# Attention projection and first feed-forward product in plain float, second stage four steps deep

### What does this kernel compute?

```python
# end of layer 0
out = jnp.einsum('bhnd,bhde->bhne', q, context) * d_inv
out = out.transpose(0, 2, 1, 3).reshape(Bx, N, Cx)
out = out @ proj_w.T + proj_b
x = out.transpose(0, 2, 1).reshape(Bx, Cx, Hx, Wx) + x
# layer 1
qkv = conv1x1(W_qkv, x)                      # scores come from the Gram matrix of x
spatial_weights = conv1x1(W_ff2, gelu(conv1x1(W_ff1, x)))
out_f = irfft2(rfft2(x) * rfft2(spatial_weights))
out_f = conv1x1(W_proj_f, out_f)
return x + out_s * gate_s + out_f * gate_f
```

### What does the change do?

The weights of the projection and of the first feed-forward product are kept whole, and each product is one matmul in plain float on unrounded data. The subtractions and the rounding that made the parts are gone, with their semaphores and buffers. The first feed-forward product moves from lag 4 to lag 3, and what follows it one step earlier as well, so that the stage is four steps deep instead of five.

```diff
-WHOLE = ["q0", "k0", "v0", "q1", "k1", "proj_s", "ff2", "gate_sf", "v1"]
-SPLIT = ["gate_fs", "proj0", "ff1", "proj_f"]
+WHOLE = ["q0", "k0", "v0", "q1", "k1", "proj_s", "ff2", "gate_sf", "v1", "proj0", "ff1"]
+SPLIT = ["gate_fs", "proj_f"]
...
# TensorE
             def turn_out(t):
                 done(pe, divided, t)
-                done(pe, out_low_done, t, 1)
+                done(pe, out_done, t, 1)
...
             def project(t):
-                done(pe, out_low_done, t)
+                done(pe, out_done, t)
                 done(pe, x1_done, t, 1)
-                mm_split(bank[:, 3, :], (high("proj0"), low("proj0")), (rounded(out_high(t)), rounded(out_low(t)))
-                         ).then_inc(projected, 1)
+                mm(bank[:, 3, :], weight("proj0"), flat(out_high(t)), start=True, stop=True).then_inc(projected, 1)
...
             def make_ff1(t):
-                x1_low_made(pe, t)
+                done(pe, x1_done, t)
                 done(pe, gelu_done, t, 1)
-                mm_split(bank[:, 5, :], (high("ff1"), low("ff1")), (rounded(x1_high(t)), rounded(x1_low(t)))
-                         ).then_inc(ff1_made, 1)
+                mm(bank[:, 5, :], weight("ff1"), flat(x1_out(t)), start=True, stop=True).then_inc(ff1_made, 1)
...
-            skewed([(0, read_out), (1, turn_out), (2, project), (3, turn_x1), (4, make_ff1), (5, add_gram), (5, make_s)])
+            skewed([(0, read_out), (1, turn_out), (2, project), (3, turn_x1), (3, make_ff1), (4, add_gram), (4, make_s)])
...
# ScalarE
-                op(rounded(out_high(t)), bank[:, 2, :], ACT.Copy).then_inc(out_done, 1)
-            def round_x1(t):
-                done(act, x1_done, t)
-                done(act, ff1_made, t, 2)
-                op(rounded(x1_high(t)), flat(x1_out(t)), ACT.Copy).then_inc(x1_high_done, 1)
+                op(flat(out_high(t)), bank[:, 2, :], ACT.Copy).then_inc(out_done, 1)
...
-            skewed([(1, copy_out), (3, copy_x1_t), (5, before_last(keep_s)), (4, make_gelu), (2, round_x1)])
+            skewed([(1, copy_out), (3, copy_x1_t), (4, before_last(keep_s)), (3, make_gelu)])
...
# VectorE
             def add_x(t):
                 done(dve, projected, t)
-                done(dve, x1_low_done, t, 2)
+                done(dve, ff1_made, t, 2)
...
-            def cut_out(t):
-                done(dve, out_done, t)
-                done(dve, projected, t, 2)
-                v.tensor_tensor(rounded(out_low(t)), bank[:, 2, :], rounded(out_high(t)).bitcast(F32), ALU.subtract
-                                ).then_inc(out_low_done, 1)
...
-            def cut_last_x1():
-                done(dve, x1_high_done, STEPS - 1)
-                v.tensor_tensor(rounded(x1_low(STEPS - 1)), flat(x1_out(STEPS - 1)),
-                                rounded(x1_high(STEPS - 1)).bitcast(F32), ALU.subtract).then_inc(last_x1_low_done, 1)
...
-            skewed([(0, divide), (1, cut_out), (2, add_x), (3, at_end(cut_last_x1)), (3, pair_x), (3, cut_gram),
-                    (4, at_end(clear_edges)), (5, pair_s)])
+            skewed([(0, divide), (2, add_x), (3, pair_x), (3, cut_gram), (4, at_end(clear_edges)), (4, pair_s)])
...
# GpSimd
-            def cut_x1(t):
-                done(pool, x1_high_done, t)
-                done(pool, ff1_made, t, 4)
-                g.tensor_tensor(rounded(x1_low(t)), flat(x1_out(t)), rounded(x1_high(t)).bitcast(F32), ALU.subtract
-                                ).then_inc(x1_low_done, 1)
...
-            skewed([(3, before_last(cut_x1)), (4, odd_x), (6, odd_s)])
+            skewed([(4, odd_x), (5, odd_s)])
```

More of the change, by code:

```diff
@@ L259, in gram_parts, with gelu @@
         def gram_parts(t): return 0 + 2 * (t % 2)
-        def out_low(t): return (5, 10)[t % 2]
         def out_high(t): return 6 + t % 2
-        def x1_high(t): return 18 + t % 2
         def x1_out(t): return 20 + t % 2
-        def x1_low(t): return 32 + t % 4
         def out_t(t): return 24 + t % 2
-        def gelu(t): return 30 + t % 2
+        def gelu(t): return 32 + t % 2
         def turned_x1(t): return (11, 13, 12, 14)[t % 4]
@@ L381, in conv_seq_kernel @@
         turned = stage("turned")
-        out_done, out_low_done = stage("out_done"), stage("out_low_done")
-        x1_high_done, x1_low_done = stage("x1_high_done"), stage("x1_low_done")
-        last_x1_low_done = stage("last_x1_low_done")
+        out_done = stage("out_done")
         gram_high_done, gram_low_done = stage("gram_high_done"), stage("gram_low_done")
@@ L482, in s_pair_read @@
                 done(eng, even_s_done, t // 2)
[L484 to L488, removed]
         def all_done(eng, s):
```

### Where does the old version spend its time?

The page is one execution under the profiler, slowest core; times in us unless marked ns, Lnnn a source line. Parts: engine busy times, 40 slices in busy tenths (PEclk is TensorE's granted clock), DMA queues, the critical chain, the costliest instruction groups (busy, mean ns, idle before and its releaser), DMA issues.

```text
span 812.0 us, 15868 instructions; the slowest of 8 cores (805.0 to 812.0 us)
## 1 busy us (share of the span) xinstructions
PE 720.9 (89%) x4447; PEld 584.1 (72%) x4447; DVE 628.2 (77%) x893; ACT 449.0 (55%) x1032; POOL 370.1 (46%) x320
## 2 busy tenths in 40 slices
PE   2689999999789999997899999999888888888775
PEld 2678888898579998986799999997444444444443
DVE  5868999995268777874555566555999999999995
ACT  2446666676346666664455555555655455546443
POOL 1000100110025545553255455554287877879786
PEclk9898999999889999999899999999999999999999
DMA  8992333332445555540100000001232332332123
GB/s 187 220 251 79 95 92 103 105 93 70 138 119 175 175 176 176 157 144 27 53 1 2 1 1 1 2 1 56 88 104 79 118 116 79 119 115 91 53 78 105
DMA packets 57012, 78.06 MB, mean 96 GB/s; under 512 B 5848, under 2 KB 24032, under 8 KB 56928
## 3 DMA queue, kind: packets, MB, share of 16 engines
q1 hardware_dynamic: 52256, 68.65, 27.9%
q0 software_dynamic: 4672, 8.39, 4.2%
HBM read 51.86 MB, written 25.17 MB: 95 GB/s over the span
## 4 chain that ended last, share of the span: by engine, by line
PE 66%; DVE 19%; issue 12%; ACT 1%; DMA 1%; DVEq 0%; POOL 0%; ACTq 0%; SPq 0%; POOLq 0%
DVE ring L1117 14%; PE bank L779 7%; PE bank L635 4%; PE bank L693 4%; PE bank L657 3%; PE bank L637 3%; PE bank L670 3%; PE bank L768 3%; PE bank L760 3%; PE bank L746 3%; PE bank L664 3%; PE bank L789 3%; PE bank L788 3%; PE bank L593 3%; PE bank L595 2%
## 5 line engine op out<-in xcount | busy, mean ns | idle before, releaser
L1117 DVE SCALAR_TENSOR_TENSOR ring<-plane_a,taps,ring 128x1024 f32<-128x1024 f32 x112 | 198.9, 1786 | 6.2 <-ACT ring L1015 2.3
L1130 DVE SCALAR_TENSOR_TENSOR ring<-plane_a,taps,ring 128x1024 f32<-128x1024 f32 x105 | 132.8, 1278 | 5.8 <-PE bank L637 3.4
L1414 POOL TENSOR_TENSOR ring_r<-ring,ring_r 128x512 fp32r<-128x512 f32 x31 | 39.9, 1288 | 115.7 <-ACT ring_r L942 115.7
L1406 POOL DMA_DIRECT2D ring_r<-in_patches x32 | 16.9, 534 | 162.1 <-PE bank L637 162.1
L1456 POOL TENSOR_TENSOR ring<-ring 128x512 f32<-128x512 f32 x31 | 58.5, 1886 | 35.7 <-ACT ring L1040 31.8
L1465 POOL TENSOR_TENSOR ring<-ring 128x512 f32<-128x512 f32 x31 | 66.7, 2155 | 16.5 <-DVE ring L1369 16.5
L593 PE MATMUL bank<-ring_r,weights_high 128*128 128x512 f32 x128 | 62.5, 489 | 10.8 <-DVE ring L1369 9.4
L1333 DVE TENSOR_TENSOR ring<-ring,bank 128x260 f32<-128x260 f32 x128 | 45.8, 421 | 33.2 <-ACT ring L993 33.2
L1444 POOL TENSOR_TENSOR ring<-ring 128x260 f32<-128x260 f32 x32 | 23.6, 737 | 95.5 <-DVE ring L1333 95.5
L779 PE MATMUL bank<-ring,squares 128*128 128x260 f32 x256 | 62.9, 389 | 1.4 <-DVE ring L1333 1.4
L1459 POOL TENSOR_TENSOR ring<-ring 128x512 f32<-128x512 f32 x31 | 60.8, 1963 | 6.6 <-POOL ring L1456 6.6
(11 more groups left out here) (172 smaller groups left out, 1948.1 us busy)
## 6 DMA issues: line engine op xcount, KB each, us to landing
ring<-x_scratch SPq DMA_DIRECT2D x64, 256.0 KB, 2.9
ring_r<-in_patches POOLq DMA_DIRECT2D x32, 256.0 KB, 3.0
q_scratch<-ring SPq DMA_DIRECT2D x32, 256.0 KB, 2.0
ring<-q_scratch SPq DMA_DIRECT2D x32, 256.0 KB, 3.1
ring<-in_x SPq DMA_DIRECT2D x32, 256.0 KB, 3.8
x_scratch<-ring SPq DMA_DIRECT2D x32, 256.0 KB, 2.5
out<-ring SPq DMA_DIRECT2D x32, 256.0 KB, 3.0
plane_a<-in_x SPq DMA_DIRECT2D x14, 512.0 KB, 10.2
```

The source lines that it names most:

```text
L1117: ins = v.scalar_tensor_tensor(out=eight(slots), in0=tap_rows(t // 2, own[m]), scalar=taps[:, own[m]:own[m] + 1], in1=eight(slots if m els ...
L1130: v.scalar_tensor_tensor(out=eight(parts(n)), in0=tap_rows(n, own[m]), scalar=taps0[:, own[m]:own[m] + 1], in1=eight(parts(n) if m else se ...
```

### How fast was the old version?

| | |
|---|---|
| time, median of 3 runs | 814.67 us (814.22 to 815.21) |
| profiled execution | 813.53 us, span of its slowest core (core 1) 812.0 us |
| spans of the eight cores | 805.0 to 812.0 us |
| PE busy | 720.9 us (89%) |
| DVE busy | 628.2 us (77%) |
| ACT busy | 449.0 us (55%) |
| POOL busy | 370.1 us (46%) |
| chain that ended last | PE 66%, DVE 19%, issue 12% |

### What happened to the run time?

The kernel needs nearly the same time, 0.29% more.

The changed kernel takes 817.14 us (median of 11 runs, 814.56 to 819.09), the kernel before, in 11 runs beside it, 814.54 us. The ratio is 1.0029, 95% interval 1.0016 to 1.0042: slower by 0.3%, some 2.4 us by the ratio and 2.6 by the medians. Some executions of any of these kernels are slow as a whole, with the cores of a die at a lower granted clock (one of the 11 of the kernel before, at 844.47 us): the ratios leave them out, the medians do not.

A forecast was written before the change was run, and what follows sets the result against it. The prediction took TensorE to bound the second stage. Full iterations +10.2, filling -2.3 and draining -4.0 us summed to +3.9, taken as +4.3 for the third stage's clock: 819.0 us, between 816.0 and 822.5.

The forecast's parts named there:

- TensorE bounds the stage: Second stage: TensorE busy the whole steady window, others 10 to 16 of 20 us, so their removed work is off the path.
- A plain product costs 0.14 us more than one in parts: TensorE, second stage: 0.85 us for a plain product against about 0.71 in parts, twice a step, +0.28 us.
- The wait of every second step: Second-stage step: an estimated 0.08 us of its 4.65 is waits for VectorE, which the shorter list removes.
- 28 full iterations cost 135.8 us where 27 cost 125.6: Second stage's full iterations: the step grows from 4.65 to 4.85 us, with one more full iteration, +10.2 us.
- The filling gives back 2.3 us: Second stage's start: one part-full iteration of about 3.5 us goes, some 1.2 us of dearer or earlier products come.
- The draining gives back 4.0 us: Second stage's end: 15.4 us instead of 19.4, one step shorter, without the last rounding, subtraction and copy and GELU round.
- The other side: Third stage's start: clock kept up returns some 3 us, filling another 2, time about 813; chance of faster 0.06.
- the few tenths added for the clock: Third stage: losses at its lower clock may shift by a few tenths, taking the sum from +3.9 to +4.3 us.

### Why was the prediction right: slower, by less than forecast?

The main cause: a plain product takes TensorE longer than the product in three rounded parts, TensorE is the engine without idle time in the second stage, and the shorter depth pays only a part of it back. The stage is a pipeline of 32 chunks: it fills, runs full iterations (steps), and drains. The step went from 4.65 to 4.89 us, some 6.1 us in 26 steps and 1.3 more in one that became full; the draining got 4.9 us shorter; the stage is 2.8 us longer, the kernel 0.29% (interval 0.16 to 0.42%), about 2.4 us. The forecast was +4.3 us, 819.0 us in a range of 816.0 to 822.5; the kernel took 817.14.

Each half was measured alone against the kernel before. With both products plain and the stage still five steps deep the kernel took 820.53 us against 813.30 (+0.89%). With the products left in parts and the stage four steps deep it took 809.89 us (-0.41%). The two together make +0.48%, the change as a whole made +0.29% and, in a second comparison, +0.37%; each of these figures is uncertain by some 0.14.

Point by point:

- *TensorE bounds the stage, the work taken off the other engines is off the path.* Right for the steps: with the rounding and the subtractions running again in the changed kernel, the step stayed at 4.887 us and the draining grew by 0.3. Not shown for the kernel as a whole: with them it took 0.13 to 0.29% longer in two comparisons. In the profiled executions that time lies behind the second stage, where the granted clock fell on more cores; the cause stays open.
- *A plain product costs 0.14 us more than one in parts.* The right kind, a little small. In the chain of waits the one is 0.86 us, the other three times 0.23 to 0.24, 0.70 in all: 0.16 more. With the projection alone made plain the step was 4.734 us.
- *The wait of every second step, 0.08 us in the mean, goes as VectorE's list gets shorter.* It went; the reason is not settled. The step of before is 4.65 us in the mean and 4.55 where it doesn't wait; afterwards it is the bare sum of its pieces: 0.93 + 0.44 + 0.86 + 0.44 + 0.86 + 0.47 + 0.89 = 4.89. The shorter list isn't needed for it: in parts and four deep, with VectorE's list as long as before, the step was 4.594, and with the removed work put back it stayed at 4.887.
- *28 full iterations cost 135.8 us where 27 cost 125.6.* The step was put at 4.85 and came out at 4.89; with the fifth iteration at 5.0, they cost 136.9. The term was 1.1 us too small.
- *The filling gives back 2.3 us.* Too little: the part-full fifth iteration of 3.7 us is gone (it is counted as a full one now), and the iterations before it got only 0.4 us longer, where 1.2 had been put in. That makes -3.3. The 0.4 are uncertain: a second execution of the changed kernel had 0.2, and the cores of one execution differ by some 3 us. In the chain of its core 1 one plain product stands ahead of a load of q of 2.7 us; the next ones run while that load is under way and are not in the chain.
- *The draining gives back 4.0 us, as the last rounding and subtraction and one round of copy and GELU are gone.* It gave 4.9 to 5.1. The reason was wrong, and that the size came near is luck. The two chains, kernel before and changed kernel (core 1 of each), from where VectorE or ScalarE first hold TensorE up:
```profile
368.71 0.68 DVE ring_r L1264
...
369.74 0.63 PE bank L720 x4
...
372.90 0.70 DVE ring_r L1264
...
373.99 0.63 PE bank L720 x4
...
377.33 0.60 ACT ring L965
...
378.07 0.47 PE bank L593
...
381.06 0.60 ACT ring L965
...
381.91 1.14 PE bank L746 x8
```
```profile
378.36 0.60 ACT ring L946
379.09 1.10 PE bank L716 x2
...
382.20 0.60 ACT ring L946
383.04 1.14 PE bank L733 x8
```

  Before, TensorE waits twice for VectorE's cut of the Gram data (L1264, then the transpose L720) and twice for a GELU (L965). After, only the two waits for a GELU (L946) are in the chain; those for VectorE, each behind a copy of ScalarE, are gone. Rounding and the parts' subtractions, on which the estimate rested, are not in the chain of before at all, and both GELUs are still in that of after. So it is the depth that pays: the plain products alone took nothing off the draining (24.9 us against 24.2). The shorter depth alone took 3.5 us off it on the two cores that kept the clock (20.7 us) and 2.1 on the median core (22.1), where rounded matmuls went from 0.23 to 0.43 us at the end. The 1.4 us from 20.7 to the changed kernel's 19.3 are what the parts cost at this depth, as rounding (0.64 us) and GpSimd's subtraction (1.29 us) then stand in the chain.
- *The other side: a shorter draining keeps the clock up in the third stage.* It didn't decide. Between 380 and 400 us the granted clock was 0.83 to 1.00 on the eight cores before and 0.91 to 1.00 after; on core 1 it went from 0.83 to 1.00. The prediction put the price of a fallen clock at some 3 us, and that size was right: from the last product of the second stage to the first inverse product of the third it took 17.1 us on cores with a clock of 1.00 and 20.0 to 20.1 on those with 0.83. But before only three of eight cores were at 20, and after, though none was, four were at 18.6 to 18.7; the medians of two executions of the changed kernel are 17.8 and 18.7 us, before 18.6.

So the sum was 10.2 - 2.3 - 4.0 = +3.9 and rounded up to +4.3 for the clock; the trace has 11.3 - 3.3 - 5.0 = +3.0 with these pieces, and the runs about +2.4 (1.3 to 3.4 by the interval). The remaining 0.6 us or so came back behind the second stage, where the clock fell less often in the profiled executions; that was not forecast and may be chance. Direction and main mechanism held, the reason for the draining did not, and the size was too large by more than a half: both sides of the balance were under-estimated, the gains by 2.0 us, the costs by 1.1, and the few tenths added for the clock had nothing behind them.

The Trainium skill, page "FP8 and Floating Point Precision", section "TensorE Precision Notes", says that true FP32 takes four passes through the array, high and low halves each with each. This trace agrees where the clock is at 1.2 GHz: a plain product takes 1.72 us, four times the 0.43 of a rounded matmul. At 2.4 GHz it takes 0.86, 3.7 times the 0.23 of a rounded one. Cutting the data by hand leaves out the product of the two low parts and so runs three matmuls, here 0.70 us.

### What carries over to other kernels?

Where TensorE has no idle time, count its passes first: three matmuls of rounded parts are cheaper than one in plain float, and the rounding and subtractions that feed them cost the step nothing here, as the engines that do them have slack. A shorter pipeline is a change of its own, here worth 0.41% by itself; in this kernel it should be had with the products in parts, with the rounding moved up so that the parts are ready. By the medians of its profiled execution some 2.1 us of that come from the draining and 1.5 from 26 steps that became 0.057 us shorter, against 1.2 for the fifth iteration, which became full; how much of the steps' part is the rounding moved up was not measured apart. Before a piece of work is said to bound the ends of a stage, look for it in the chain of waits there. An item in the steady step has to be multiplied by the number of steps before it is set against a one-time gain at the ends: 0.24 us times 26 outweighed 4.9.

### What did the runs show of the hardware?

The gap between rounded matmuls is not that of plain ones. The Trainium skill, page "TensorE: Matmul & The Clock Gate", section "Back-to-back issue gap", has N / 2.4 + 2.5 ns for an isolated warm matmul, 216 ns at 512 columns. A quarter of the plain product, 0.215 us, fits it; a rounded matmul of 128x512 took 0.23 to 0.24. An estimate from that formula for three parts is 0.65 us; the trace has 0.70, and the measurement decides.

At the lower clock the difference between the two forms is larger in microseconds. Core 1 in the filling, the kernel before and the changed one (granted clock 0.75 and 0.77 in 220 to 240 us):
```profile
234.92 0.43 PE bank L593
235.35 0.43 PE bank L594
235.77 0.43 PE bank L595
```
```profile
226.86 1.72 PE bank L699 x2
...
230.05 2.66 DMA ring<-q_scratch
```
Three parts take 1.28 us, the plain product 1.72, both at TensorE's 1.2 GHz: 0.44 us more, against 0.16 at 2.4 GHz. In this chain the filling pays it once, as the load of q at 230.05 (2.66 us here) then sets when the next read-out starts; that the 0.4 us up to the fifth read-out are this, the spread of the cores does not let one say.

The granted clock can fall inside the draining. With the products in parts and the stage four deep TensorE waited 2.52 us for VectorE's last subtraction on all eight cores. Two of them went on at full clock and drained in 20.7 us, six did not and took 22.0 to 22.2.
